# Soft attention over the normalised rows, Wv behind the sums, norm rows without their repeated channels, and a schedule drawn up anew

**Profiler page.** The page is one execution under the profiler, slowest core; times in us unless marked ns, Lnnn a source line. Parts: engine busy times, 40 slices in busy tenths (PEclk is TensorE's granted clock), DMA queues, the critical chain, the costliest instruction groups (busy, mean ns, idle before and its releaser), DMA issues. The chain is left out here.

```text
span 339.4 us, 8738 instructions; the slowest of 8 cores (330.0 to 339.4 us)
## 1 busy us (share of the span) xinstructions
PE 311.5 (92%) x3070; PEld 256.3 (76%) x3070; DVE 267.9 (79%) x694; ACT 201.3 (59%) x386; POOL 77.1 (23%) x118
## 2 busy tenths in 40 slices
PE   8998887979999999979989989899999998899985
PEld 8987666858778767757858767676677978589975
DVE  5369789784978977976886899779978797659985
ACT  2179483783676897858656676787867372620100
POOL 8516234261332102340121031202101000001100
PEclk9999997896999999979987999999999999699997
DMA  7938101020240333100122002223113242101000
GB/s 175 291 102 263 39 17 56 2 71 20 54 112 18 61 64 78 21 2 19 36 56 39 0 3 43 62 49 71 40 30 65 56 89 54 34 0 43 23 1 29
DMA packets 29029, 19.43 MB, mean 57 GB/s; under 512 B 21787, under 2 KB 25975, under 8 KB 28987
## 3 DMA queue, kind: packets, MB, share of 16 engines
q1 hardware_dynamic: 28987, 18.87, 22.6%
HBM read 13.99 MB, written 3.65 MB: 52 GB/s over the span
## 5 line engine op out<-in xcount | busy, mean ns | idle before, releaser
L1502 DVE TENSOR_REDUCE nm<-S 99x4 f32<-99x788 f32 x48 | 45.9, 972 | 7.7 <-PE S L1156 7.6
L1290 ACT ACTIVATE S<-S 99x792 int16<-99x792 f32 x48 | 39.1, 830 | 9.9 <-PE S L1190 7.6
L1335 ACT ACTIVATE PA<-S 99x792 f32<-99x792 f32 x48 | 39.2, 830 | 8.9 <-PE S L1179 8.4
L1489 DVE SCALAR_TENSOR_TENSOR stA<-hiA,Wa,S 128x396 fp32r<-128x396 f32 x48 | 29.8, 622 | 7.6 <-ACT hiA L1290 6.7
L1700 DVE SCALAR_TENSOR_TENSOR acc<-G,gate,acc 128x192 f32<-128x192 f32 x71 | 29.2, 414 | 4.9 <-PE G L1081 3.4
L1264 PE MATMUL G<-ones 99*99 99x99 f32 x238 | 28.1, 278 | 1.1 <-POOL ones L1779 1.1
L1264 PEld LDWEIGHTS G<-ones 99*99 99x99 f32 x238 | 26.2, 191 | 2.4 <-POOL ones L1779 1.1
L1039 PE MATMUL G<-W_map_high,XT_high 128*99 128x192 f32 x96 | 26.0, 271 | 0.0
L1201 PE MATMUL G<-SB,vB 99*32 99x198 f32 x384 | 23.1, 356 | 2.1 <-issue 1.4
L1040 PE MATMUL G<-W_map_low,XT_high 128*99 128x192 f32 x96 | 24.9, 259 | 0.0
L1041 PE MATMUL G<-W_map_high,XT_low 128*99 128x192 f32 x96 | 24.9, 259 | 0.0
(11 more groups left out here) (209 smaller groups left out, 812.0 us busy)
## 6 DMA issues: line engine op xcount, KB each, us to landing
stB<-heads_scratch SPq DMA_DIRECT2D x128, 37.1 KB, 2.0
XT<-x_dram SPq DMA_DIRECT2D x16, 294.0 KB, 3.3
heads_scratch<-parts SPq DMA_DIRECT2D x16, 148.5 KB, 3.1
SB<-w_e_dram SPq DMA_DIRECT2D x1, 1536.0 KB
out_dram<-acc SPq DMA_DIRECT2D x6, 192.0 KB, 2.6
PA<-wmap_dram SPq DMA_DIRECT2D x2, 288.0 KB, 4.6
PA<-w_b_dram SPq DMA_DIRECT2D x1, 576.0 KB
rows<-H SPq DMA_DIRECT2D x4, 74.2 KB
```

Of the source, the lines that this page charges most:

```text
L1290: return nc.scalar.activation(dst, src, ACT.Copy, scale=scale)
L1335: nc.scalar.activation(PA[0:T, (PAIRS * i + p) % D_PARTS].rearrange("p h c r -> p h (c r)"), bank(f"soft.psc{p}", i)[0:T, :, 0:2 * ROWS], ...
L1489: v.scalar_tensor_tensor(stA[:, g, s], hiA[:, (GROUPS * i + g) % D_HIGH, :, columns], low_rows[:, s:s + 1], bank(f"soft.pqk{g}", i)[:, :, ...
L1502: v.tensor_reduce(nm[:, (GROUPS * i + g) % 2, pair], scores[:, :, :, 1:], AX.X, ALU.max, negate=True)\
```

**Timings so far.**

| what | value |
|---|---|
| time, median of 3 runs | 340.31 us (338.73 to 342.74) |
| span of the profiled execution, slowest core (4) | 339.4 us |
| spans of the eight cores | 330.0 to 339.4 us |
| granted clock, core 4 | 0.949 of full speed |
| TensorE matmuls | 311.5 us, 92% |
| VectorE | 267.9 us, 79% |
| ScalarE | 201.3 us, 59% |
| GpSimd | 77.1 us, 23% |
| TensorE idle until VectorE's stA (line 1156) | 3.3 us |
| TensorE idle until VectorE's nms (line 1027) | 2.7 us |

**Task.**

```python
tokens = concat([class_token, patches @ W_map.T + b_map]) + positions
x = (tokens - mean(tokens)) / sqrt(var(tokens) + eps) * ln_w + ln_b      # one mean per image
xh = x.reshape(n, 197, 12, 16)
q, k, v = (einsum('bshd,hed->bshe', xh, W) + b for W, b in ((Wq, bq), (Wk, bk), (Wv, bv)))
h = tokens + softmax(q k^T / 4) v
h = concat([cls_tok, h])
h = h + fixed_point_attention(layernorm(h))      # values rounded to 2^-16 and 2^-8, no softmax
h = h + two_of_eight_experts(layernorm(h))
```

**Change tried.** Softmax weights now multiply the normalised rows `xp` themselves, which have a channel of ones beside each head's 16; a later product with `Wv` turns the weighted sums into values and leaves the sum of the weights in a 17th column. It takes the place of a transpose. The product that made v and its copy are gone, and `xp` has three buffers. In both norms VectorE writes 192 channels and a step of its own copies the last 64 behind them, on ScalarE or VectorE. The factor 65536 of the first is got by scaling the variance by 2^-32 ahead of its power of -1/2. Every step of the plan has two durations, for how long it holds the engine and for when its result is there, with other ranks. The placing of `Wv` is a step of its own at the start.

```diff
+VALUES = 4 * (DH + 1)
...
-D_XT, D_TOK, D_STACK, D_V, D_H, D_H2, D_ROWS, D_XTC, D_ACC, D_HM, D_PARTS, D_HIGH = 2, 3, 2, 2, 3, 2, 3, 2, 2, 2, 4, 2
+D_XT, D_TOK, D_STACK, D_V, D_H, D_H2, D_ROWS, D_XTC, D_ACC, D_HM, D_PARTS, D_HIGH, D_XP = 2, 3, 2, 2, 3, 2, 3, 2, 2, 2, 4, 2, 3
...
+    add("embed.xn", "DVE", (536, 630), f"embed.rstd embed.xw soft.pz2-{D_XP}")
...
-    add("embed.pv", "PE", 1060, "embed.xT0 embed.xT1 setup.wv", "G", "embed.v")
-    add("embed.v", "ACT", 510, f"embed.pv soft.pz2-{D_V}")
...
+        add(f"soft.pz{g}", "PE", (700, 974), f"soft.p{2 * g} soft.p{2 * g + 1}" + (f" soft.pz{g - 1}" if g else ""), "G", f"soft.z{g}")
+        either(f"soft.z{g}", {"ACT": (232, 345), "DVE": (274, 365)}, f"soft.pz{g} soft.pzt-1")
+    add("soft.pzt", "PE", (950, 1180), "soft.z0 soft.z1 soft.z2 setup.wv", "S", "soft.hm")
...
-    add("qkv.var", "DVE", 180, "qkv.mv")
-    add("qkv.rstd", "POOL", 740, "qkv.var")
-    add("qkv.scale", "DVE", 190, "qkv.rstd")
-    add("qkv.x2a", "DVE", 1130, "qkv.scale qkv.pxT-1")
-    add("qkv.x2", "DVE", 440, "qkv.x2a")
...
+    add("qkv.var", "DVE", (69, 171), "qkv.mv")
+    add("qkv.rstd", "POOL", (675, 710), "qkv.var")
+    add("qkv.x2a", "DVE", (590, 680), "qkv.rstd qkv.pxT-1")
+    add("qkv.x2", "DVE", (275, 368), "qkv.x2a")
+    either("qkv.twice", {"ACT": (160, 280), "DVE": (120, 215)}, "qkv.x2")
...
-    OVERLAP = {"ACT": 100, "DVE": 85, "POOL": 45}
-    LATENCY = {"PE": 150, "ACT": 140, "DVE": 120, "POOL": 120, "SP": 2000, "DMA": 0}
+    WAKE = {"PE": 50, "ACT": 25, "DVE": 25, "POOL": 67, "SP": 60, "DMA": 0}
     FILLER, KEPT_FREE, FILLED = 170.0, 100.0, 1.0
-    SWITCH, STAY, LEAN = 95.0, 9353.81, {"DVE": 123.19}
-    STAGGER, WINDOW = 27775.23, 100.0
-
-    BACK = {"move": -204192.59, "setup": 243223.75, "load": 138916.15, "embed": -40985.58, "soft": -88224.31, "qkv": -15954.91,
...
-    EXTRA = {"move.qk": 11218.07, "move.heads": 13716.97, "move.rows": 18789.9, "qkv.hi": -8802.09, "qkv.lo": -3332.54, "setup.high0_e": -4086.29,
...
+    SWITCH, STAY, LEAN = 95.0, 2160.17, {"DVE": 44.13}
+    STAGGER, WINDOW = 29671.43, 100.0
+
+    BACK = {"move": 22609.8, "setup": 469664.31, "load": 271810.95, "embed": -76230.97, "soft": -86058.85, "qkv": -44545.33, "fixed": -50955.64,
...
+    EXTRA = {"move.qk": 101151.95, "move.heads": 233394.09, "move.rows": -72107.34, "qkv.hi": 309922.96, "qkv.lo": -162731.35,
...
-        steps = {(n, i): ({e: ns - self.OVERLAP.get(e, 0.0) for e, ns in engines.items()}, self.home(n, i, fills), emptied_by and (emptied_by, i), [self.named(a, i) for a in after])
+        steps = {(n, i): (engines, self.home(n, i, fills), emptied_by and (emptied_by, i), [self.named(a, i) for a in after])
...
-                cost = min(ns + self.LATENCY[e] for e, ns in steps[k][0].items())
+                cost = min(late + self.WAKE[e] for e, (_, late) in steps[k][0].items())
...
-                _, e, start = min((max(free[e], begin) + ns + self.LATENCY[e] + self.LEAN.get(e, 0.0), e, max(free[e], begin))
-                                  for e, ns in engines.items())
+                _, e, start = min((max(free[e], begin + self.WAKE[e]) + late + self.LEAN.get(e, 0.0), e, max(free[e], begin + self.WAKE[e]))
+                                  for e, (_, late) in engines.items())
...
-                    start = max(start, at) + self.SWITCH * (tiling_of(k[0]) != tiling)
+                    start = max(start, at + self.WAKE[e]) + self.SWITCH * (tiling_of(k[0]) != tiling)
...
+            (ns, late), fills = steps[k][0][e], steps[k][1]
...
             free[e] = start + ns
-            end[k] = start + ns + self.LATENCY[e]
+            end[k] = start + late
...
-        xp = sb("xp", [T, 2, HEADS, HEAD_ROWS])
+        xp = [sb(f"xp{d}", [T, 2, HEADS, HEAD_ROWS]) for d in range(D_XP)]
         xTA = sb("xTA", [128, GROUPS, ROWS])
-        vA = [sb(f"vA{d}", [T, 2, HEADS, 32]) for d in range(D_V)]
...
-        Wv = Wa[:, GROUPS * 4 * PART:GROUPS * 5 * PART].rearrange("p (g m) -> p g m", g=GROUPS)
-        low_rows = Wa[:, GROUPS * 5 * PART:]
+        Wv = Wa[:, GROUPS * 4 * PART:-2].rearrange("p (g j e) -> p g j e", g=GROUPS, j=4)
+        low_rows = Wa[:, -2:]
...
+            def last_channels_twice(self, x, n):
+                return self.copy(x[:, 0:n, W:], x[:, 0:n, WA:W])
+
+            def qkv_twice(self, i):
+                self.wait("qkv.x2", i)
+                self.last_channels_twice(x2, 2).then_inc(engine_done[self.key]["qkv"], 1)
+
+            def route_twice(self, u):
+                self.wait("route.x3", u)
+                self.last_channels_twice(x3, tiles_in(u)).then_inc(engine_done[self.key]["route"], 1)
...
-            def v_float(i):
-                pe.wait_ge(*done("embed.xT0", i))
-                pe.wait_ge(*done("embed.xT1", i))
-                b = vacant("embed.pv", i)
-                for t in (0, 1):
-                    for g in range(GROUPS):
-                        o = t * W + g * PART
-                        last = mm(b[0:T, o:o + PART], xTA[:, g, tile_rows(t)], Wv[:, g, :], start=True, stop=True)
-                last.then_inc(pe_done["embed"], 1)
...
-                pe.wait_ge(*done("embed.v", i))
                 pe.wait_ge(*done(f"soft.p{2 * g}", i))
                 pe.wait_ge(*done(f"soft.p{2 * g + 1}", i))
-                weighted("soft", i, g, vA[i % D_V], PA)
+                weighted("soft", i, g, xp[i % D_XP], PA)
...
-                        last = flip(b[0:T, t, g * 128:(g + 1) * 128], zA[:, g, tile_rows(t)], ident[:])
+                        last = mm(b[0:T, t, g * VALUES:(g + 1) * VALUES], zA[:, g, tile_rows(t)],
+                                  Wv[:, g].rearrange("p j e -> p (j e)"), start=True, stop=True)
...
-            def v_kept(i):
-                act.wait_ge(*done("embed.pv", i))
-                if i >= D_V:
-
-                    act.wait_ge(*done("soft.pz2", i - D_V))
-                copy(vA[i % D_V][:, :, :, 0:DH],
-                     bank("embed.pv", i)[0:T, 0:2 * W].rearrange("p (t h e) -> p t h e", t=2, h=HEADS))\
-                    .then_inc(act_done["embed"], 1)
...
-                for pair in (0, 1):
-                    rows = slice(pair * PART, (pair + 1) * PART)
-                    last = copy(Wv[rows, :, 32 * pair:32 * pair + 32], placed[rows])
+                act.wait_ge(*done("setup.pwv"))
+                placed = bank("setup.pwv", 0)[:, 0:96].rearrange("p (g n e) -> p g n e", g=GROUPS, n=2)
+                for j in range(4):
+                    rows = slice(32 * j, 32 * j + 32)
+                    last = copy(Wv[rows, :, j, 0:DH], placed[rows, :, j % 2])
...
             def tokens_normed(i):
                 dve.wait_ge(*done("embed.rstd", i))
                 dve.wait_ge(*done("embed.xw", i))
-                if i:
-
-                    for k in (0, 1):
-                        dve.wait_ge(*done(f"embed.pxT{k}", i - 1))
+                if i == 1:
+                    dve.wait_ge(consts_made, CONSTS)
+                if i >= D_XP:
+
+                    dve.wait_ge(*done("soft.pz2", i - D_XP))
                 in_heads = [rows.rearrange("p t (h e) -> p t h e", h=HEADS) for rows in (xn[:], lnb[:])]
-                v.scalar_tensor_tensor(xp[:, :, :, 0:DH], in_heads[0], rstdA[:, i % D_TOK], in_heads[1], ALU.mult, ALU.add)\
+                v.scalar_tensor_tensor(xp[i % D_XP][:, :, :, 0:DH], in_heads[0], rstdA[:, i % D_TOK], in_heads[1], ALU.mult, ALU.add)\
                     .then_inc(dve_done["embed"], 1)
...
             def heads_of(i):
-                return bank("soft.pzt", i)[0:T, :, 0:HEADS * HEAD_ROWS].rearrange("p t (h e) -> p t h e", h=HEADS)
+                return bank("soft.pzt", i)[0:T, :, 0:GROUPS * VALUES].rearrange("p t (h e) -> p t h e", h=HEADS)
...
-            def row_variance(stage, i, mv, var, tiles=2):
+            def row_variance(stage, i, mv, var, tiles=2, scale=1.0):
                 dve.wait_ge(*done(f"{stage}.mv", i))
-                v.tensor_scalar(var[:, 0:tiles], mv[:, 0:tiles, 1], EPS, None, ALU.add).then_inc(dve_done[stage], 1)
+                v.tensor_scalar(var[:, 0:tiles], mv[:, 0:tiles, 1], EPS, scale, ALU.add, ALU.mult)\
+                    .then_inc(dve_done[stage], 1)
...
-            def qkv_scale(i):
+            def qkv_scaled(i):
                 dve.wait_ge(*done("qkv.rstd", i))
-                v.tensor_scalar(scaleB[:], rstdB[:], 2.0 ** 16, None, ALU.mult).then_inc(dve_done["qkv"], 1)
-
-            def qkv_scaled(i):
-                dve.wait_ge(*done("qkv.scale", i))
                 if i:
 
                     dve.wait_ge(*done("qkv.pxT", i - 1))
                 for t in (0, 1):
-
-                    for place, channels in ((slice(0, W), slice(0, W)), (slice(W, W + WB), slice(WA, W))):
-                        last = v.tensor_scalar(x2[:, t, place], H[:, i % D_H, t, channels], mvB[:, t, 0:1],
-                                               scaleB[:, t:t + 1], ALU.subtract, ALU.mult)
```

(131 more changed lines are left out.)

184 lines of the change are left out of this document (85 added, 99 removed).

**Effect.** New time over old: 0.9628, so faster.

The changed kernel takes 328.24 us (median of 4 runs, 326.39 to 328.35), against 339.88 us for the kernel before on the same chip. The ratio is 0.9628, with a 95% interval from 0.9569 to 0.9688. It is 11.6 us faster, where 8.3 us were forecast. In some executions of any of these kernels the cores of one die, or of both, show a lower granted clock and take longer; all ratios, and all times and spans of the experiments, are of the executions without that.

The account below looks back on a forecast made before the run. The prediction took TensorE to bound the kernel: 340.3 us, less 5 us of its saved work and 3 us of shorter waits, gives 332.3 us. It predicted 332 us, between 324 and 340 us.

Parts of the forecast that it names:

- What bounds, and what the change takes off it: TensorE sets the pace, busy 311.5 of 339.4 us; the change takes 8.1 + 10.1 - 10.7 = 7.5 us off it.
- the new product of 68 columns: On TensorE, replacing six transposes of zA per image: 10.7 us, the old 64-column product's cost times 68/64.
- about 5 us: On VectorE: 64-column halves of both norms (6.0 and 4.1 us) go, short copies at half their cost come.
- How much of it comes through: Of TensorE's 7.5 us, 5 us shorten the time; program start and end lack the removed work, some savings become gaps.
- VectorE and the new order, 3 us: Lighter VectorE and ScalarE, with an order from separate occupying and finishing times, shorten TensorE's waits: 3 us.
- bare and filled waits: TensorE's waits, some 28 us bare and 28 us filled with products of ones; claimed to shorten by 3 us.
- the longer chain of the norms: Norms' chain gains one handover to the copy, loses the scaling by 65536 and two narrow pieces; taken as even.
- The way to the other side: New order places an image's long chains worse; TensorE loses two 4 us stretches net: 344 us; slower by over 1%: 0.08.

**Why the prediction was right, and where it was not.**

The forecast was 332 us, between 324 and 340 us, with 0.80 on faster; 328.24 us were measured.

**The main cause.** The gain of 11.6 us (ratio 0.9628) comes from the lighter work together with ranks of the planner that were chosen for it; of the kernels tried, none with only one of the two had a shorter time. The whole new work with the planner, durations and ranks of before took 339.83 us (1.0016 of before). The old work with the new planner took 357.01 us (1.0585), and forced into the new order 343.10 us (1.0092). With all of the change but the rank constants, the kernel took 341.43 us, 13.2 us more than with them. In the profiled executions, on the mean of the eight cores, TensorE is busy for 5.4 us less than before (301.5 against 306.9 us) and idle for 6.3 us less (20.4 against 26.7 us). What was not tried is a new search of ranks for the old work, with two durations a step: how much such a search would gain by itself stays open.

**What bounds, and what the change takes off it: right.** The forecast put TensorE as the bound and its work at 7.5 us less, with 10.7 us for the new product of 68 columns. That product took 10.8 us, and TensorE was busy for 303.3 us instead of 311.5 us on the slowest cores. That this is 8.2 us and not 7.5 us is no finer proof, as those two cores had clocks of 0.958 and 0.949. VectorE was busy for 6.5 us less, where about 5 us were forecast.

**How much of it comes through: near in size, but not for the reason given.** The forecast let 5 of the 7.5 us through, as a saved product often becomes a gap. TensorE's mean busy time did fall by 5.4 us, but how much of a saved product is lost depends on the order. In the order of the changed kernel next to nothing is: with six products an image put back, as large as the product that went, 10.9 us busy, the kernel took 11.2 us more, 10.0 us more with the clock held equal. In the order of the kernel before all of it is: the same lighter work, put into that order, took 346.45 us, with TensorE idle for 31.4 us on the slowest core and its filling products up from 32.8 to 37.2 us. Cutting these back to their old number changed little (347.47 us), so the waits of the old order are what held it.

**VectorE and the new order, 3 us: the step that failed.** The forecast took a lighter VectorE and the new order for a small bonus on top of the work, 3 us out of bare and filled waits. With the rank constants of before the changed kernel was 13.2 us slower, and with the two narrow norm pieces put back on VectorE (9.0 us busy) it was 11.5 us slower, 339.77 us. TensorE's bare idle time fell by 6.6 us on the slowest core (27.9 to 21.3 us) and by 6.3 us on the mean, twice what was forecast; the filled waits did not shrink (32.8 and 33.4 us). The two parts of the forecast are not independent, so they can't be added: the product and the pieces, put back one at a time, cost 22.7 us together, about twice what the whole change gained. That the sum still came within 4 us is in part luck. The forecast also took the longer chain of the norms as even, and no run tried that by itself.

**The way to the other side: real, but not taken.** The forecast named an order that places the chains worse, at 344 us. Orders of that kind are what the old ranks make of the new work (341.43 us) and the new ranks of the old work (357.01 us). It did not happen to the change as made.

**What the forecast left out: the clock.** It treated TensorE's clock as given. Over all cores, the new work with the planner of before has a mean clock of 0.941, the kernel before 0.963. At a clock between 0.950 and 0.960 its cores take 329.9 us, those of before 335.5 us and those of after 322.6 us. So with the clock held equal the lighter work is worth 5.6 us under the old planner and the new planner 7.3 us more; the lower clock of the slowest core took the first of these back. The change as made has 0.954 and lost little by it: with the clock held equal its span is 12.9 us shorter than before, and 11.6 us of time were measured. That the clock makes the difference, and not longer waits, is shown by two cores of that program in one execution, 328.0 us at 0.964 and 339.1 us at 0.919: TensorE was idle for 28.1 and 27.4 us, but the same 3046 products kept it busy for 299.9 and 311.7 us. Why the new work drew a lower clock with the planner of before was not tried by itself.

**What to carry to other kernels.**

Where a search has fitted an order to a kernel, taking work out of that order, or planning anew with the old constants, can price it wrongly: here both said that the lighter work gained nothing. Test the work and the order fitted to it together, and each alone only to see whether they hang together. Then read the spans of all cores beside their clocks before saying that a change brought nothing, for the slowest core's time hid 5.6 us here. And a bounding engine that is over 90% busy does not tell what work on it costs: in one order 10.9 us of products cost 11.2 us, and in another, with TensorE 91% busy, lighter work saved nothing.

**What the hardware showed that I had not expected.**

- The clock is part of the price of work on another engine. With norm pieces of 9.0 us put back on VectorE, the mean clock of all cores went from 0.954 to 0.934 and their mean span rose by 10.8 us, of which 5.4 us were left with the clock held equal.
- The same program gets different clocks on cores that run side by side: 0.918 to 0.958 in the profiled execution with the narrow pieces put back, with spans of 327.8 to 338.0 us. By the spans and clocks of its cores, a hundredth of mean clock is worth 2.7 us there, and 2.8 us in the kernel before. The granted clock in the records was full or half (2.4 or 1.2 GHz) and nothing else. The Trainium skill, in "TensorE: Matmul & The Clock Gate", Part 1, describes this gate as one that is at half rate by default and that activity opens, and says that the number of products at half rate differs between runs of one kernel. The traces agree on the second for the cores of one execution, with mean clocks of 0.918 to 0.958 over the same 3016 records. That the clock also falls in the midst of work is seen in 17 us at 0.51 on core 3, behind a stretch in which TensorE was busy for 15.27 of 17 us.
- A stretch of about the same busy time on TensorE, 15.00 of 17 us in the kernel after, was followed by full clock. So the busy times of these two stretches do not tell why the clock fell behind one and not behind the other; that stays open.
